# Moving VectorE's routing and reciprocal steps, and a GpSimd scatter, to other places in the attention pipeline

### Which function is being tuned?

```python
scores = einsum('bhqd,bhkd->bhqk', Q, K) / sqrt(dk)
probs = softmax(scores)
intervened = probs with key 0 set to 0, divided by its sum
combined = probs + 0.5 * (intervened - probs)
x = layernorm(x + (combined @ V) @ Wo.T + bo)
logits = x @ gate_w.T                       # 8 experts
m, sel = top_k(logits, 2)                   # sparse-mixer routing weights
mask1 = (m1 - logits) / max(|logits|, m1) > 0.02    # the same for the second choice
for e in range(8):
    h = silu(x @ w1[e].T) * (x @ w3[e].T)
    out += wte[:, e:e+1] * (h @ w2[e].T)
x = layernorm(x + out)
```

### What does the change do?

Five places move. The routing parts 0 to 4 of batch b - 2 go to later steps: part 0 from (g, k) = (0, 0) to (0, 2), part 1 from (0, 2) to (0, 4), part 2 from (0, 4) to (0, 6), part 3 from (1, 4) to (0, 7), part 4 from (2, 0) to (1, 6). ScalarE's magnitudes and exponentials for the routing go one step later. The reciprocals go two steps later, to (1, 2) and (1, 4). The first transpose of a batch's sums waits for all six steps of the normalisation of the batch before, not five. On GpSimd the wait ahead of the bias add asks for 14 routing steps (parts 0 to 3), not 12 (parts 0 to 2), and the scatter of second choices stands ahead of the key split of period g = 1, not ahead of the residual of period g = 2.

```diff
-        ROUTE = {(0, 0): 0, (0, 2): 1, (0, 4): 2, (1, 4): 3, (2, 0): 4, (2, 4): 5}
+        ROUTE = {(0, 2): 0, (0, 4): 1, (0, 6): 2, (0, 7): 3, (1, 6): 4, (2, 4): 5}
...
-                    if (g, k) == (0, 2) and is_seq(b - 2):
+                    if (g, k) == (0, 3) and is_seq(b - 2):
                         magnitudes(b - 2)
-                    if (g, k) == (0, 6) and is_seq(b - 2):
+                    if (g, k) == (0, 7) and is_seq(b - 2):
                         routing_exp(b - 2)
...
                 b, g = divmod(u, NG)
                 if g == 0 and b > 0:
-                    dve.wait_ge(s_norm, NORM * (b - 1) + 5)
+                    dve.wait_ge(s_norm, NORM * b)
                 dve.wait_ge(s_pv_ready, u + 1)
...
                     if is_seq(b - 1):
-                        if (g, k) in ((1, 0), (1, 2)):
-                            reciprocals(b - 1, k // 2)
+                        if (g, k) in ((1, 2), (1, 4)):
+                            reciprocals(b - 1, k // 2 - 1)
...
                     if is_seq(b - 2):
 
-                        pool.wait_ge(s_rt, RT * (b - 2) + 12)
+                        pool.wait_ge(s_rt, RT * (b - 2) + 14)
...
                     if is_seq(b - 2):
                         count_rows(b - 2)
+                    if is_seq(b - 3):
+                        scatter(b - 3, 1)
                     if is_seq(b + 2) and b + 2 > 0:
                         split_qk(b + 2, 1)
                 if g == 2:
-                    if is_seq(b - 3):
-                        scatter(b - 3, 1)
                     if is_seq(b - 1):
                         residual(b - 1)
```

### Where does the old version spend its time?

The page is one execution under the profiler, slowest core; times in us unless marked ns, Lnnn a source line. Parts: engine busy times, 40 slices in busy tenths (PEclk is TensorE's granted clock), DMA queues, the critical chain, the costliest instruction groups (busy, mean ns, idle before and its releaser), DMA issues. The chain is left out here.

```text
span 1231.9 us, 23022 instructions
## 1 busy us (share of the span) xinstructions
PE 1125.6 (91%) x7053; PEld 550.7 (45%) x7053; DVE 943.0 (77%) x1344; ACT 803.8 (65%) x1595; POOL 680.5 (55%) x983
## 2 busy tenths in 40 slices
PE   5899998999989989989999888899999999999996
PEld 2222222222222222222222222258998999999962
DVE  6778999999999999999999999954545554443334
ACT  1378887777877877878787777764443444335536
POOL 4224357666676576676766655575655433333335
PEclk9899999999999999999999999999999999999998
DMA  6433434343444435343433434343434433321146
GB/s 186 143 107 103 118 112 113 105 140 111 120 120 113 131 96 141 117 115 116 137 110 110 124 102 137 112 118 82 90 75 97 93 78 78 77 65 43 41 155 264
DMA packets 170073, 138.42 MB, mean 112 GB/s; under 512 B 84563, under 2 KB 146647, under 8 KB 169952
## 3 DMA queue, kind: packets, MB, share of 16 engines
q1 hardware_dynamic: 160064, 117.22, 34.9%
q0 software_dynamic: 8688, 18.14, 4.4%
q10 hardware_dynamic: 1200, 1.57, 0.5%
HBM read 94.59 MB, written 42.19 MB: 111 GB/s over the span
## 5 line engine op out<-in xcount | busy, mean ns | idle before, releaser
L788 ACT ACTIVATE probs_sb<-ring_ps 128x512 f32<-128x512 f32 x1024 | 558.1, 598 | 152.8 <-PE ring_ps L601 144.5
L974 DVE TENSOR_REDUCE rowmax_sb<-mx_ps 128x4 f32<-128x2048 f32 x256 | 585.2, 2286 | 39.4 <-PE mx_ps L590 36.5
L601 PE MATMUL ring_ps<-region_sb 74*128 74x512 bf16 x1024 | 315.8, 388 | 1.9 <-ACT probs_sb L788 1.9
L613 PE MATMUL acc_ps<-probs_sb,values_sb 128*32 128x512 f32 x2048 | 273.2, 606 | 0.6 <-DVE TN_sb L983 0.6
L1533 POOL DMA_INDIRECT y_d<-probs_sb,values_sb x135 | 132.4, 981 | 196.0 <-DVE probs_sb L1272 167.1
L601 PEld LDWEIGHTS ring_ps<-region_sb 74*128 74x128 bf16 x1024 | 79.0, 97 | 319.4 <-ACT probs_sb L788 251.9
L890 ACT ACTIVATE xT_sb<-region_sb 128x512 f32 x78 | 49.1, 630 | 190.4 <-PE mx_ps L716 189.0
L590 PE MATMUL mx_ps<-k_maxima_sb,q_maxima_sb 32*128 32x512 bf16 x1024 | 101.9, 388 | 72.4 <-DVE rowmax_sb L974 72.4
L1461 POOL DMA_INDIRECT rows_d<-sent_sb,pos_sb x128 | 126.3, 987 | 44.9 <-issue 43.1
L1280 DVE TENSOR_TENSOR probs_sb<-mx_ps,probs_sb 128x1024 f32<-128x1024 f32 (+1 forms) x78 | 84.3, 1081 | 76.1 <-PE mx_ps L716 76.1
L732 PE MATMUL ring_ps<-region_sb,probs_sb 128*128 x1080 | 136.1, 278 | 2.5 <-DVE probs_sb L1280 2.4
(11 more groups left out here) (180 smaller groups left out, 1159.2 us busy)
## 6 DMA issues: line engine op xcount, KB each, us to landing
region_sb<-k_parts_d SPq DMA_DIRECT2D x64, 288.0 KB
region_sb<-q_parts_d SPq DMA_DIRECT2D x60, 288.0 KB
k_parts_d<-k_parts_sb SPq DMA_DIRECT2D x48, 256.0 KB
k_maxima_sb<-k_parts_d SPq DMA_DIRECT2D x256, 32.0 KB, 2.9
probs_sb<-y_d SPq DMA_DIRECT2D x32, 256.0 KB, 5.3
q_maxima_sb<-q_parts_d SPq DMA_DIRECT2D x244, 32.0 KB, 3.1
values_sb<-rows_d SPq DMA_DIRECT2D x57, 132.0 KB, 2.2
q_parts_d<-q_parts_sb SPq DMA_DIRECT2D x16, 384.0 KB, 2.8
```

What stands on the lines that cost most here:

```text
L601: nc.tensor.matmul(bank, KS[b % 2][0:KR + MR, h, P * c:P * (c + 1)], QS[b % 2][0:KR + MR, h, :], start=True, stop=True).then_inc(s_ring_re ...
L613: last = nc.tensor.matmul(acc_ps[VW * j:VW * (j + 1), 0, :], VE[b % 2][:, c, HG * g + j, :], PT[u % 2][:, j, c, :], start=(c == 0), stop=( ...
L788: nc.scalar.activation(PT[u % 2][:, i // QC, i % QC, :], ring_bank("st", u, i), ACT.Exp, scale=SCALE).then_inc(s_ring_done, 1)
L974: V.tensor_reduce(rowmax[u % 2][:, :].rearrange("p (j c) -> p j c", c=QC)[:, :, c], mx_ps[:, :, :], axis=AXX, op=ALU.max, negate=True).the ...
```

### What were the times without the change?

| what | value |
|---|---|
| median of 3 runs | 1236.61 us (1233.65 to 1239.3) |
| the profiled execution | 1233.65 us, span 1231.9 us |
| TensorE busy | 1125.6 us, 91% |
| VectorE busy | 943.0 us, 77% |
| ScalarE busy | 803.8 us, 65% |
| GpSimd busy | 680.5 us, 55% |

### Did it help?

New time over old: 1.0514, so slower.

The changed kernel takes 1299.86 us (median; 1298.67 to 1303.69) against 1237.28 us of the kernel before in the same runs: a ratio of 1.0514, 95% interval [1.048, 1.0549]. It is 63 us slower, more than twice the +26 us that were forecast, and above the forecast range. The profiled execution took 1306.58 us, its span is 1304.8 us.

A forecast was written before the change was run, and what follows sets the result against it. VectorE's order was taken to set the attention stage's pace, about 2.85 us a step; the gain, longer gaps, transfer stall and part 5 summed to about +2 us a batch over 14 batches, some 26 us: 1263 us, range 1228 to 1288.

The forecast's parts named there:

- +26 us that were forecast: Whole kernel: about +2 us a batch over 14 batches, some 26 us, giving 1263 us; chance of slower 0.65.
- the forecast range: Whole kernel's time: 1228 to 1288 us, likeliest 1263 us.
- The spare time: SyncE's x load: issued at 415.18, projection that needs it ran at 421.83, counted as 6.6 us of slack.
- this very chain: GpSimd's split of the maxima 8 to 10 us later, holding SyncE's x load: 0 to 1.5 us of stall.
- VectorE's gaps: Attention stage: parts 2, 3 and a transpose in one gap, part 4 and another transpose in another: 0.7 to 1.6 us a batch.
- The gain: Routing part 3's product, 1.295 us against a neighbour's 0.224: 1.07 us returned, about 0.85 showing in the pace.
- Routing part 5 met the key split: VectorE's routing part 5 now meets GpSimd's key split: 0 to 1 us added.

The follow-up runs named there:

- after: The whole change (routing parts, ScalarE's functions, reciprocals, waits and scatter moved) against the kernel before: 1299.86 us, ratio 1.0514.

### Why the kernel became slower, and why the forecast was only half of it

**The main cause: GpSimd's scatter ahead of the key split made two transfers late.** With the scatter put back and all else as changed, the kernel took 1259.56 us instead of 1299.86. By the ratios to the kernel before, 1.0148 and 1.0514, the scatter's place makes about 45 of the 63 us (the two medians differ by 40). GpSimd works in program order, and behind the key split stands the split of the row maxima for the next unit, whose parts the scores of that unit read. That split moved from 2.8 to 9.6 us after the first reduction of its period g = 2. SyncE waits for it in its own program order and keeps back the x load of a later batch, which does not depend on it. In ten of the eleven batches from b = 3 to 13 TensorE then waited for the split maxima, for x or for both (in one batch 1.46 and 1.60 us), and VectorE's step (3, 0), the time from the first reduction of period g = 3 to the second, grew from a mean of 3.37 to 6.03 us. With the x load issued ahead of the split maxima the wait for x vanished and the time was 1277.92 us. The waits at this place sum to about 23 us of the profiled execution; the rest of the 45 us was not taken apart, though the clock, below, has part of it.

**The spare time was counted wrongly; this is the step that failed.** The forecast named this very chain. It put the split of the maxima 8 to 10 us later, set against that 6.6 us of slack from the issue of the x load to the projection that reads it, and entered 0 to 1.5 us of stall a batch into its sum. These two figures themselves differ by 1.4 to 3.4 us. The slack was too large besides, because the load needs most of that time to land. The list of transfers of the kernel before has, among its rows (size, median us from issue to landing):

```profile
xT_sb<-xT SPq DMA_DIRECT2D x16, 256.0 KB, 3.5
```

So 6.65 - 3.5 = 3.1 us were spare (3.5 with the 3.1 us that landing takes in after). The runs agree with a wait of delay less spare time: the reciprocals alone delay the split by 1.4 us and no transfer is waited for at this place, the scatter alone by 4.4 us and the median step grew by 0.95 us, the whole change by 6.85 us and the median step grew by 3.2 us. The delay was put too high, at 8 to 10 us against these 6.85, so the forecast's errors worked against each other in part. It also missed that the split maxima themselves could be late, for which TensorE waited up to 1.5 us.

**Two delays shared one piece of spare time.** The reciprocals moved alone cost 0.8% (1249.97 us), the scatter alone 1.2% (1256.76 us), both together, with the routing left as before, 4.1% (1292.26 us). Either delay mostly fits in what is spare; the second falls on the path almost in full. GpSimd had some spare time of its own, too: before, with the key split done, the split of the maxima still waited 0.96 us for ScalarE. The late reciprocals put the key split 2.4 us later in its stage and the scatter 5.4 us; less 0.96 us, that gives within 0.1 us the 1.4 us, the 4.4 us and, for the sum, the 6.85 us by which the split of the maxima moved. The routing moves do not delay it: without them it came 9.6 us after the first reduction all the same.

**VectorE's gaps were sized rightly.** Parts 2 and 3 of the routing now share one gap between reductions with a transpose, and part 4 shares another with the next transpose. The forecast was 0.7 to 1.6 us a batch for the two periods g = 0 and 1 that hold them. The two steps went from 2.86 to 4.00 and to 4.22 us, others shrank, and the two periods grew by 1.1 us together. With the scatter put back these gaps are nearly all that is left: a batch is 1.26 us longer than before, and the time 1.5%, 18 us.

**The gain came too and was outweighed.** The product of routing part 3, which makes the thresholds, fell from 1295 to 218 ns, as forecast, since GpSimd waits until it is done, and step (1, 4), where it had stood, went from 3.68 to 2.73 us. With the reciprocals moved alone, without that wait, the slow place only moved: the product took 0.16 us, but the next instruction of part 3 took 1.12 us beside a product of GpSimd's. The Trainium skill, page "SBUF — State Buffer", section "Who interferes with whom", says that a VectorE instruction with two SBUF inputs and a GpSimd instruction that reads SBUF exclude each other on a shared port, the later one waiting for the whole of the other. The trace agrees: the product has both inputs in SBUF and paid 1.07 us beside GpSimd's add, which began just ahead of it in the kernel before:

```profile
404.13 1.27 POOL L1388 TENSOR_TENSOR attn_sb<-T_sb 128x512 f32<-128x512 f32 x1
...
404.18 1.30 DVE L1068 TENSOR_TENSOR factor_sb<-magnitudes_sb,top_sb 128x64 f32<-128x64 f32 x1
```

**Routing part 5 met the key split, as forecast** (0 to 1 us). Its product with two inputs took 710 ns in after against 225 before (means of 400 to 620 us), and step (2, 4) grew by 0.28 us at the median.

**The clock was not in the forecast.** The granted clock was 1.00 from 60 to 800 us before and 0.95 after. It fell from its higher to its lower level, 1.00 to 0.50, nine times from 100 to 800 us in after and not once in the kernel before. The stretches of one such fall, in after (busy us of each engine, then the granted clock, the DMA share and GB/s):

```profile
core 0: us, PE busy (x) PEld busy (x) DVE busy (x) ACT busy (x) POOL busy (x), PEclk, DMA share, GB/s
...
346.00:347.00 1.00, 1.00 (x10) 0.11 (x2) 0.53 (x1) 0.89 (x3) 1.00 (x1) 1.00 0.99 300
347.00:348.00 1.00, 0.02 (x1) 0.00 (x0) 0.00 (x0) 0.69 (x2) 0.89 (x3) 1.00 0.84 279
348.00:349.00 1.00, 0.00 (x0) 0.00 (x0) 0.00 (x0) 0.00 (x0) 0.85 (x3) 0.86 0.07 23
349.00:350.00 1.00, 0.85 (x1) 0.50 (x2) 0.00 (x0) 0.00 (x0) 0.00 (x0) 0.50 0.14 29
...
358.00:359.00 1.00, 1.00 (x8) 0.00 (x0) 0.90 (x5) 0.24 (x1) 0.00 (x0) 0.52 0.56 201
359.00:360.00 1.00, 1.00 (x7) 0.40 (x3) 0.17 (x1) 0.43 (x1) 0.65 (x3) 1.00 0.78 160
```

TensorE stood still from 347 to 349 us, waiting for x, and then ran at 0.50 until about 359. In the Trainium skill, page "TensorE: Matmul & The Clock Gate", section "What's actually happening", the two levels are 1.2 GHz and 2.4 GHz; the 0.50 and 1.00 of the rows agree. The three batches between 198 and 521 us without a fall took 52.5 to 52.6 us; what the batches with one, up to 735 us, took above 52.55 sums to about 11 us, an estimate of the clock's share in the profiled execution. Not every fall cost time: the batch of 364 to 416 us had one and took 52.6 us. The falls at (3, 0), four of the nine, go with the late transfers: with the scatter moved alone there were two, both at (3, 0) and in the batches of 54.8 and 55.1 us, and with the scatter put back there was none at this place and the clock was 0.99 to 1.00 between 100 and 700 us. The other five began around the start of period g = 2, ahead of the late transfers; in one, at 331.5 us, TensorE had just waited 0.86 us for VectorE's transpose. Falls there came four times with the reciprocals moved alone and twice with the scatter put back, so they come without late transfers too; why the changed kernel had more of them stays open. They cost little here: of three batches with only such a fall two took 52.6 us and one 53.3 us, with shorter waits at (3, 0). What of the loss at (3, 0) is wait and what is clock was not tried apart on the chip.

### What carries over to other kernels?

When an instruction moves on an engine that works in program order, list what stands behind it there, and what stands behind those in the queues that they release: a load that needs none of that work can still be held up by the transfer ahead of it. Spare time is the time from issue to use less the time to land, and all delays on one chain share it once: add them up before the spare time is taken off. Work moved into the gap of a two-engine handover is free only up to the length of the gap; here about 0.6 us of 2.85.

### What was not expected of the hardware?

The clock's falls depend on more than the wait at (3, 0): around 455 us TensorE was kept waiting 1.46 and 1.60 us and the clock stayed at 1.00, while around 348 us, after waits of 0.67 and 2.13 us with the same 2.2 us of matmuls between them, it fell to 0.50 for about 10 us. The second batch had had an earlier fall, from 331.5 to 338.5 us, the first had not. So single batches took 52.6 or 58.1 us with the same program.
